# First layer of experts: gates applied to each expert's output in PSUM instead of to its input

## Chip, cores and metric

The program runs on the 8 cores of one Trainium2 chip, each core with two of the sixteen sequences; the cores exchange nothing. The metric is the device time of the slowest core, in microseconds (us). A matmul engine (PE, TensorE), a vector engine (DVE, VectorE), an activation engine (ACT, ScalarE), GpSimd (POOL) and a queue of DMA issues (SP, SyncE) work side by side and meet at semaphores.

## The reference

A "macaron" network of six layers on x (16, 256, 128), float32. Only the first kind of FFN, used in layers 1 and 3, bears on this case:

```
logits = flat @ router_w.T                       # E = 8 experts, D = 128, d_ff = 512
probs = softmax(logits)
topk_p, topk_i = top_k(probs, 2)
topk_w = topk_p / maximum(topk_p.sum(-1), 1e-09)
combine = zeros((T, E)).at[arange(T)[:, None], topk_i].add(topk_w)
out = 0
for e in range(E):
    out = out + square(relu(flat @ w_fc[e].T)) @ w_proj[e].T * combine[:, e:e + 1]
out = out + square(relu(flat @ shared_fc.T)) @ shared_proj.T
...
x = x + 0.5 * ffn0(layernorm(x));  x = x + attn0(layernorm(x));  x = x + 0.5 * ffn0(layernorm(x))
x = x + 0.5 * ffn1(layernorm(x));  x = x + attn1(layernorm(x));  x = x + 0.5 * ffn1(layernorm(x))
```

ffn1 has 64 small experts, of which 8 are taken, with silu. Every expert is computed for every token; the gate (combine) is zero for those that are not chosen.

## The kernel before

PHASES lists the six layers: F0, A0, F0, F1, A1, F1 (phases 0 to 5). Each phase handles the two sequences as items 0 and 1, one behind the other. Activations lie transposed, features on the 128 partitions and 256 tokens on the free axis (N = 256). Float32 products are made of three matmuls (`three`): each factor is split into a high part and a remainder (xthi and xtlo, w0hi and w0lo, hhi and hlo), and high*high, high*low and low*high are added in PSUM.

An F0 item is 18 units of work (NU0), two 128-row chunks of the hidden layer in each: units 0 and 1 belong to the shared expert, four units to each pair of experts behind it, two to each expert. For a unit, PE makes the up product (6 matmuls of 256 columns), ACT takes relu out of PSUM into r_f and squares it into h_f, POOL makes hhi, DVE makes hlo, and PE makes the down product (6 matmuls) five units later (LAG = 5). Five PSUM banks matter here: up products go round banks 0 to 2, the two accumulators (`acc_of`) share bank 3, bank 6 (MISC) serves the small work.

The gates enter before the hidden layer. As relu(sx)^2 = s^2 relu(x)^2 for s >= 0, the kernel multiplies the normalised x by the square root of the gate. `gate0` is the chain of 17 small DVE steps that makes the gates; `sqrt_of` takes the root on POOL between them, `gated_x` makes a gated copy xe of x for each expert on POOL (two instructions for each, one for each 128 tokens), `turn_xe` transposes the two copies of a pair on PE, `xe_hi_of` and `xe_lo_of` split them on ACT and DVE. The ups of units 2 to 17 then read xehi and xelo, so that they need the gates; the downs of all units add up in one accumulator, which `acc_out` copies to SBUF with ACT, and `turn_acc` transposes back.

Each engine's program is written out by hand, step by step: f0_item on each engine runs over the units c, and `prepare` puts the small work for the neighbouring items at given steps. Weights come in pieces of 384 KB through four stage buffers: SP waits until the piece four places back has been split, POOL makes the high part (`pieces_hi`), DVE the remainder (`piece_lo`). Twelve pieces carry the weights of F0 and are split during item 0 of phase 0, four those of A0 (item 1 of phase 0), eleven those of F1 (phase 2, every other one by ACT: BY_ACT).

## Time and profile before

| | |
|---|---|
| median of 3 runs | 424.36 us (423.67 to 425.22) |
| the profiled execution: its time | 424.17 us |
| its span (slowest core, first to last instruction) | 422.2 us |
| spans of the eight cores | 417.9 to 422.2 us |
| PE, PEld, DVE, ACT, POOL busy | 86, 76, 71, 67, 56 % |

The span is counted on the slowest core, core 7, and all rows below are of it. The time of the execution is 2 us above the span. The four F0 items are called items 1 to 4 from here on: 1 and 2 in phase 0, 3 and 4 in phase 2. Start times are us from the span's start. Busy shares are means over six layers whose limits differ; a group of instructions shows how long one took and how long its engine sat idle before it, and what ended that idle time.

### The profile page before, as it was taken

The numbers are of one execution on the slowest core, as the hardware profiler recorded it, in microseconds if no ns is written. First come the engines' busy times: TensorE is split into PE (matmuls) and PEld (weight loads), VectorE is DVE, ScalarE is ACT, GpSimd is POOL, SyncE is SP. The second block draws the span as 40 slices with busy tenths as digits, with TensorE's granted clock in tenths as the row PEclk, the third lists the DMA queues.
The fourth block names the chain that finished last, engine by engine and source line by source line (L and its number), as shares of the span: only waits on it lengthen the run. The fifth ranks groups of instructions, "written<-read, shape, count | busy, mean of one in ns | idle before, by whom it ended". The sixth has DMA issues, their size and how long they took to land.

```text
span 422.2 us, 8610 instructions; the slowest of 8 cores (417.9 to 422.2 us)
## 1 busy us (share of the span) xinstructions
PE 362.4 (86%) x2868; PEld 318.9 (76%) x2868; DVE 298.8 (71%) x882; ACT 284.0 (67%) x671; POOL 235.9 (56%) x351
## 2 busy tenths in 40 slices
PE   1386879999999978896997998999989989898996
PEld 1286868997776757795997987989756657797995
DVE  3678967947646573897699688674768876868753
ACT  1366567758878455883888666766778967676773
POOL 3899799924434346969873064235557751134053
PEclk9999999999999999997898999899969999999999
DMA  7626402100000000222110100000000000000000
GB/s 190 149 87 187 131 2 74 47 31 2 2 2 4 0 2 3 74 77 68 45 57 1 28 1 2 2 0 2 2 2 0 3 2 2 1 2 0 14 2 13
DMA packets 7853, 13.80 MB, mean 33 GB/s; under 512 B 1313, under 2 KB 4130, under 8 KB 7810
## 3 DMA queue, kind: packets, MB, share of 16 engines
q1 hardware_dynamic: 7810, 13.26, 11.4%
q8 instruction: 23, 0.38, 0.3%
q14 instruction: 20, 0.16, 0.1%
HBM read 12.99 MB, written 0.26 MB: 31 GB/s over the span
## 4 chain that ended last, share of the span: by engine, by line
PE 42%; POOL 20%; DVE 19%; issue 12%; ACT 4%; DMA 1%; SPq 0%; DVEq 0%; POOLq 0%; ACTq 0%
PE bank L1259 9%; PE bank L1260 8%; PE bank L1261 8%; POOL xe L593 7%; POOL hhi L606 7%; PE bank L1594 4%; DVE hlo L1085 3%; DVE h_f L1133 3%; PE bank L1617 3%; PE bank L1465 2%; POOL w0hi L572 2%; PE bank L1583 2%; DVE xn L942 2%; PE bank L1560 2%; DVE masked L1162 2%
## 5 line engine op out<-in xcount | busy, mean ns | idle before, releaser
L728 ACT ACTIVATE r_f<-bank 128x512 f32<-128x512 f32 (+1 forms) x140 | 82.2, 587 | 29.6 <-PE bank L1261 28.0
L1085 DVE TENSOR_TENSOR hlo<-h_f,hhi 128x512 fp32r<-128x512 f32 (+1 forms) x108 | 84.3, 794 | 13.0 <-POOL hhi L606 10.9
L666 POOL TENSOR_SCALAR probs<-probs,rsums 128x128 f32<-128x128 f32 (+1 forms) x128 | 51.1, 412 | 44.1 <-DVE rsums L1176 43.8
L609 POOL TENSOR_TENSOR hlo<-h_f,hhi 128x512 fp32r<-128x512 f32 x32 | 42.1, 1320 | 50.4 <-ACT hhi L744 50.4
L1133 DVE TENSOR_TENSOR h_f<-bank,r_f 128x512 f32<-128x512 f32 x64 | 43.9, 689 | 34.8 <-PE bank L1465 31.8
L826 ACT ACTIVATE probs<-masked,negmax 128x128 f32<-128x128 f32 (+1 forms) x128 | 53.5, 421 | 19.1 <-DVE negmax L1162 18.6
L744 ACT ACTIVATE hhi<-h_f 128x512 fp32r<-128x512 f32 (+1 forms) x68 | 42.0, 618 | 34.8 <-DVE h_f L1133 33.9
L606 POOL TENSOR_SCALAR hhi<-h_f 128x512 fp32r<-128x512 f32 x72 | 54.4, 762 | 14.6 <-ACT h_f L736 14.4
L1162 DVE CUSTOM_DVE_ANT_0 masked<-bank,consts 128x128 f32<-128x128 f32 (+1 forms) x128 | 36.0, 319 | 34.6 <-PE bank L1585 34.1
L736 ACT ACTIVATE h_f<-r_f 128x512 f32<-128x512 f32 x72 | 45.4, 632 | 5.5 <-DVE hlo L1085 3.9
L593 POOL TENSOR_SCALAR xe<-xn,gate 128x128 f32<-128x128 f32 x64 | 45.1, 715 | 2.1 <-DVE gate L1015 2.1
L1259 PE MATMUL bank<-xehi,w0hi 128*128 128x256 f32 x128 | 38.8, 303 | 7.8 <-DVE xelo L1078 5.3
L1259 PE MATMUL bank<-hhi,w0hi 128*128 128x256 f32 x144 | 43.0, 299 | 0.6 <-ACT acc_sb L693 0.6
L1259 PE MATMUL bank<-hhi,w1hi 128*128 128x256 f32 x132 | 42.1, 319 | 0.8 <-ACT acc_sb L693 0.8
L1260 PE MATMUL bank<-hlo,w0hi 128*128 128x256 f32 x144 | 41.2, 286 | 0.0
L1259 PE MATMUL bank<-xthi,w1hi 128*128 128x256 f32 x132 | 39.3, 298 | 2.1 <-DVE w1lo L917 2.1
L1261 PE MATMUL bank<-hhi,w0lo 128*128 128x256 f32 x144 | 41.1, 286 | 0.0
L1260 PE MATMUL bank<-xtlo,w1hi 128*128 128x256 f32 x132 | 38.0, 288 | 0.0
L1261 PE MATMUL bank<-xthi,w1lo 128*128 128x256 f32 x132 | 37.8, 286 | 0.0
L577 POOL TENSOR_TENSOR rstd<-var,nhalf 128x2 f32<-128x2 f32 x12 | 9.5, 792 | 50.5 <-DVE var L937 50.5
L1260 PE MATMUL bank<-hlo,w1hi 128*128 128x256 f32 x132 | 36.8, 279 | 0.0
L1261 PE MATMUL bank<-hhi,w1lo 128*128 128x256 f32 x132 | 36.8, 279 | 0.0
(162 smaller groups left out, 1072.2 us busy)
## 6 DMA issues: line engine op xcount, KB each, us to landing
stage<-in_w SPq DMA_DIRECT2D x23, 384.0 KB, 3.2
stage<-in_wqkv SPq DMA_DIRECT2D x4, 384.0 KB, 3.7
wout<-in_wout SPq DMA_DIRECT2D x1, 512.0 KB, 5.1
sel<-in_sel SPq DMA_DIRECT2D x1, 384.0 KB, 6.3
stage<-in_wa SPq DMA_DIRECT2D x1, 384.0 KB, 3.2
x<-in_x SPq DMA_DIRECT2D x2, 128.0 KB, 5.0
wo<-in_wo SPq DMA_DIRECT2D x1, 256.0 KB
out<-x SPq DMA_DIRECT2D x2, 128.0 KB, 2.2
```

What stands on the lines that cost most here:

```text
L593: ins = nc.gpsimd.tensor_scalar(xe[:, q % 2, e, j, :], xn[:, it, j, :], gate[:, it, j, 2 * q + e:2 * q + e + 1], 1.0, ALU.mult, ALU.mult)
L606: nc.gpsimd.tensor_scalar(hi, h, 1.0, 1.0, ALU.mult, ALU.mult).then_inc(hi_made.by(g), 1)
L666: ins = nc.gpsimd.tensor_scalar(p, p, rsums[:, u % PR, t:t + 1], 1.0, ALU.mult, ALU.mult)
L728: nc.scalar.activation(r_f[:, g % RR, 0:n], bank[g % UPB][:, 0:n], func).then_inc(act_made.by(g), 1)
L736: nc.scalar.activation(h_f[:, g % HR, :], r_f[:, g % RR, :], ACT.Square).then_inc(h_made.by(g), 1)
L826: ins = nc.scalar.activation(dst, src, ACT.Exp, bias=negmax[:, u % PR, t:t + 1], scale=-1.0, accum_out=sums[:, u % PR, t:t + 1])
L1085: nc.vector.tensor_tensor(hlo[:, g % RING, 0:n], h_f[:, g % HR, 0:n], hhi[:, g % RING, 0:n].bitcast(F32), ALU.subtract).then_inc(lo_made.b ...
L1133: ins = nc.vector.tensor_tensor(h, bank[gate_bank(ph, it, c)][:], r, ALU.mult)
L1162: ins = nc.vector.tensor_tensor_reduce(out=MASKEDS[a.kind][:, u % MASKED_BUFS, cols], in0=bank[u % 2][:, cols], in1=mask[:, cols], scale=- ...
L1259: nc.tensor.matmul(o, whi, vhi, start=start, stop=False)
L1260: nc.tensor.matmul(o, whi, vlo, start=False, stop=False)
L1261: return nc.tensor.matmul(o, wlo, vhi, start=False, stop=stop)
```

## The change

The ups of all units read the shared xthi and xtlo. Each expert's down product is a PSUM group of its own (9 groups for an item: the shared expert and 8 experts, two units in each), in half a bank, banks 3 and 4 in turn (`group_bank`, `down_of_group`). The gates are split in three bf16 parts by three more steps of `gate0` (20 in place of 17, without the root), transposed on PE (`turn_cw`), copied to gt0 by ACT (`cwt_of`) and spread over the 128 partitions by one-hot matmuls (`spread`, 2 for a pair of experts, bf16, 256 columns) into bank 5. ACT copies the spread gates of a pair to gs in SBUF (`spread_copy`, 128x512). DVE multiplies each expert's group by its gates into gated (`gated_of`, 128x256), and copies group 0 to acc_sb; POOL adds each gated group to acc_sb (`sum_of_group`, 128x256). Eight of these sums replace the copy `acc_out` of an F0 item.

Nine groups end later than one accumulator did, so that in the item behind an F0 item all small work of `prepare` comes one step later (`since`). The gates of the very first item are made during units 0 to 4 (START_GATES) and transposed at unit 5; before, they were made ahead of unit 2. ACT makes the high parts of 5 of the 12 pieces of F0's weights. Behind A0, three ups in place of two are made within the attention (A_UPS). F1's first units use two banks in place of three for their spread gates. Two small DMAs, of ident_b and sel0, are issued behind the second half of x, ahead of the fifth piece.

```diff
-A_UPS = {"A0": (18, 20), "A1": (18, 20, 21)}
+GROUPS = 1 + E0
+BEHIND_F0 = 1
+START_GATES = {0: (1, 2, 3, 4), 1: (5, 6, 7, 8, 9), 2: (10, 11, 12, 13), 3: (14, 15, 16, 17), 4: (18, 19, 20)}
+TURN_GATES = {"F0": 0, "F1": 0, "A": 1, "start": 5}
+GATED = {2 * k + LAG + 2: k for k in range(GROUPS)}
+SPREAD = {4 * q + LAG + 2: q for q in range(PAIRS)}
+SPREAD_COPY = {4 * q + LAG + 2: q for q in range(PAIRS)}
+A_UPS = {"A0": (18, 20, 21), "A1": (18, 20, 21)}
...
+        BY_ACT = [i for i in range(*P0) if i in (0, 2, 5, 8, 11)] + [i for i in range(*P1) if (i - P1[0]) % 2 == 0]
...
-                for j in range(BT):
-                    ins = nc.gpsimd.tensor_scalar(xe[:, q % 2, e, j, :], xn[:, it, j, :],
-                                                  gate[:, it, j, 2 * q + e:2 * q + e + 1], 1.0, ALU.mult, ALU.mult)
...
+            def sum_of_group(ph, it, k):
+
+                pool.wait_ge(gated_done.sem, gated_done.at(ph, it, k + 1))
+                if k > 1:
+                    pool.wait_ge(acc_summed.sem, acc_summed.at(ph, it, k - 1))
+                nc.gpsimd.tensor_tensor(acc_sb[:, it, :], acc_sb[:, it, :], gated[:, k % 2, :],
+                                        ALU.add).then_inc(acc_summed.sem, 1)
...
+            def spread_copy(ph, it, q):
+
+                act.wait_ge(spread_done.sem, spread_done.at(ph, it, q + 1))
...
+                nc.scalar.activation(gs[:, q % 2, :], bank[SPREAD_BANK][:], ACT.Copy).then_inc(spread_copied.sem, 1)
...
+            def gated_of(ph, it, k):
+
+                dve.wait_ge(down_done.sem, down_done.at(ph, it, 2 * k + 2))
+                b = bank[group_bank(ph, it, k)]
+                if k == 0:
...
+                    nc.vector.tensor_copy(acc_sb[:, it, :], b[:, 0:N]).then_inc(gated_done.sem, 1)
+                    return
+                e = (k - 1) % 2
+                dve.wait_ge(spread_copied.sem, spread_copied.at(ph, it, (k - 1) // 2 + 1))
...
+                nc.vector.tensor_tensor(gated[:, k % 2, :], b[:, 0:N], gs[:, (k - 1) // 2 % 2, N * e:N * e + N],
+                                        ALU.mult).then_inc(gated_done.sem, 1)
...
+                for e in range(2):
+                    mm = nc.tensor.matmul(bank[SPREAD_BANK][:, N * e:N * e + N], sel0[:, 2 * q + e, :], gt0[:, it, :],
+                                          start=True, stop=True)
+                mm.then_inc(spread_done.sem, 1)
...
+            def down_of_group(ph, it, c):
+                k, s = c // 2, slot(ph, it, c)
+                if c % 2 == 0:
...
+                    elif gated_done.past(ph, it, k - 1):
+                        pe.wait_ge(gated_done.sem, gated_done.at(ph, it, k - 1))
...
-                    if c < SHU:
-                        if ph == 0 or it:
-                            up_of_tokens(ph, it, c)
-                    else:
-                        q, n = divmod(c - SHU, PAIR_UNITS)
-                        if n == 0:
-                            pe.wait_ge(xe_lo.sem, xe_lo.at(ph, it, q + 1))
-                        e = n // (PAIR_UNITS // 2)
-                        up(ph, it, c, w0hi, w0lo, [(xehi[:, q % 2, e, :], xelo[:, q % 2, e, :])] * 2)
+                    if ph == 0 or it or c >= len(A_UPS["A0"]):
+                        up_of_tokens(ph, it, c)
```

Three places of the engines' orders. First PE, at unit 2 of the first item of the program: the last shared up and the transposes of the gated copies xe with the first gated up behind them. Before:

```order
L1260 MATMUL bank<-xtlo,w0hi 128x256
L1261 MATMUL bank<-xthi,w0lo 128x256
L1305 MATMUL bank<-consts,xe 128x128 [waits xe_ready]
L1305 MATMUL bank<-consts,xe 128x128 x3
L1259 MATMUL bank<-xehi,w0hi 128x256 [waits xe_lo,w_lo]
L1260 MATMUL bank<-xelo,w0hi 128x256
```

The same place now:

```order
L1320 MATMUL bank<-xtlo,w0hi 128x256
L1321 MATMUL bank<-xthi,w0lo 128x256
L1319 MATMUL bank<-xthi,w0hi 128x256 [waits w_lo]
L1320 MATMUL bank<-xtlo,w0hi 128x256
L1321 MATMUL bank<-xthi,w0lo 128x256
```

Unit 2 waits for its weights alone; the transposes and the wait for xe_lo are gone.

Second POOL, from its first piece of weights in the first item. Before (xe are the gated copies, hhi the high part of a unit):

```order
L582 TENSOR_TENSOR g_sq<-g_w,phalf 128x4 [waits gate_dve]
L593 TENSOR_SCALAR xe<-xn,gate 128x128 [waits gate_dve]
L593 TENSOR_SCALAR xe<-xn,gate 128x128
L593 TENSOR_SCALAR xe<-xn,gate 128x128 [waits gate_dve]
L593 TENSOR_SCALAR xe<-xn,gate 128x128 x3
L606 TENSOR_SCALAR hhi<-h_f 128x512 [waits h_by_act]
L593 TENSOR_SCALAR xe<-xn,gate 128x128 x2
L606 TENSOR_SCALAR hhi<-h_f 128x512 [waits h_by_act]
```

Now, at unit 9 of the same item, where the sums of the groups have begun:

```order
L623 TENSOR_SCALAR w0hi<-stage 128x768 [waits dma_stage1]
L635 TENSOR_TENSOR acc_sb<-acc_sb,gated 128x256 [waits gated_done]
L647 TENSOR_SCALAR hhi<-h_f 128x512 [waits down_done,h_by_act] x2
L623 TENSOR_SCALAR w0hi<-stage 128x768 [waits dma_stage2]
L635 TENSOR_TENSOR acc_sb<-acc_sb,gated 128x256 [waits acc_summed,gated_done]
L647 TENSOR_SCALAR hhi<-h_f 128x512 [waits down_done,h_by_act] x2
```

The eight copies that stood ahead of or between the first two hhi are gone; from unit 9 on, every second hhi stands behind a sum that waits for DVE.

Third DVE and ACT at the start. Before, DVE had the gates' steps between the first two pieces of weights (w0lo):

```order
L917 TENSOR_TENSOR w0lo<-stage,w0hi 128x768 [waits w_hi]
L977 TENSOR_REDUCE g_l<-bank 128x16 [waits logits]
L979 TENSOR_REDUCE g_s<-g_l 128x2 [waits logits_read]
L981 TENSOR_TENSOR g_e<-g_l,g_s 128x16 [waits gate_dve]
L917 TENSOR_TENSOR w0lo<-stage,w0hi 128x768 [waits w_hi]
```

Now all four pieces stand ahead of the first step:

```order
L954 TENSOR_TENSOR w0lo<-stage,w0hi 128x768 [waits w_hi_by_act]
L954 TENSOR_TENSOR w0lo<-stage,w0hi 128x768 [waits w_hi]
L954 TENSOR_TENSOR w0lo<-stage,w0hi 128x768 [waits w_hi_by_act]
L954 TENSOR_TENSOR w0lo<-stage,w0hi 128x768 [waits w_hi]
L1016 TENSOR_REDUCE g_l<-bank 128x16 [waits logits]
L1018 TENSOR_REDUCE g_s<-g_l 128x2 [waits logits_read]
L1020 TENSOR_TENSOR g_e<-g_l,g_s 128x16 [waits gate_dve]
```

ACT's exponential g_x waits for g_e, and stands ahead of ACT's first relu (r_f) before and now; two pieces of weights stand ahead of it now.

## Rows read from the trace of the kernel before

**Rows 1.** The page: chain that ended last, by engine and by line.

```profile
PE 42%; POOL 20%; DVE 19%; issue 12%; ACT 4%; DMA 1%; SPq 0%; DVEq 0%; POOLq 0%; ACTq 0%
PE bank L1259 9%; PE bank L1260 8%; PE bank L1261 8%; POOL xe L593 7%; POOL hhi L606 7%; PE bank L1594 4%; DVE hlo L1085 3%; DVE h_f L1133 3%; PE bank L1617 3%; PE bank L1465 2%; POOL w0hi L572 2%; PE bank L1583 2%; DVE xn L942 2%; PE bank L1560 2%; DVE masked L1162 2%
```

**Rows 2.** Windows, F0 items: length; busy PE, PEld, DVE, ACT, POOL; clock; DMA; GB/s.

```profile
11.88:54.97 43.09, 29.22 (x208) 27.35 (x208) 34.94 (x79) 23.94 (x42) 37.70 (x44) 1.00 0.49 132
54.97:88.00 33.03, 29.49 (x239) 28.26 (x240) 25.81 (x37) 24.47 (x44) 31.22 (x42) 1.00 0.16 49
157.97:191.58 33.61, 28.81 (x234) 27.48 (x234) 24.42 (x54) 24.86 (x46) 25.77 (x36) 1.00 0.16 48
191.58:229.35 37.77, 31.65 (x237) 30.68 (x237) 30.74 (x56) 28.46 (x50) 29.62 (x41) 0.91 0.16 48
```

**Rows 3.** Timeline, PE: start, us, what; in brackets the idle time before.

```profile
18.96 1.12 PE L1305 MATMUL bank<-consts,xe 128*128 128x128 f32 x4 [4.80 <-POOL xe L593]
21.58 0.55 PE L1259 MATMUL bank<-xehi,w0hi 128*128 128x256 f32 x1 [1.50 <-DVE xelo L1078]
...
29.97 0.28 PE L1259 MATMUL bank<-hhi,w0hi 128*128 128x256 f32 x1
30.09 0.28 PE L1260 MATMUL bank<-hlo,w0hi 128*128 128x256 f32 x1
...
159.74 2.29 PE L1560 MATMUL bank<-wout,ot 128*128 128x128 f32 x19
...
194.51 0.66 PE L1305 MATMUL bank<-consts,xe 128*128 128x128 f32 x4 [3.56 <-POOL xe L593]
```

**Rows 4.** Timeline, ACT: relu of unit 2 in phase 0; of units 1 and 2 in phase 2.

```profile
23.23 0.60 ACT L728 ACTIVATE r_f<-bank 128x512 f32<-128x512 f32 x1 [2.52 <-PE bank L1261]
...
157.97 0.59 ACT L728 ACTIVATE r_f<-bank 128x512 f32<-128x512 f32 x1
...
164.89 0.60 ACT L728 ACTIVATE r_f<-bank 128x512 f32<-128x512 f32 x1 [0.75 <-PE bank L1261]
```

**Rows 5.** Groups by line: count, busy us, mean ns, idle before and releaser.

```profile
L1085 DVE TENSOR_TENSOR hlo<-h_f,hhi 128x512 fp32r<-128x512 f32 x104 | 82.7, 808 | 13.0 <-POOL hhi L606 10.9 <-ACT hhi L744 2.1
L606 POOL TENSOR_SCALAR hhi<-h_f 128x512 fp32r<-128x512 f32 x72 | 54.4, 762 | 14.6 <-ACT h_f L736 14.4
L593 POOL TENSOR_SCALAR xe<-xn,gate 128x128 f32<-128x128 f32 x64 | 45.1, 715 | 2.1 <-DVE gate L1015 2.1
L609 POOL TENSOR_TENSOR hlo<-h_f,hhi 128x512 fp32r<-128x512 f32 x32 | 42.1, 1320 | 50.4 <-ACT hhi L744 50.4
L917 DVE TENSOR_TENSOR w0lo<-stage,w0hi 128x768 fp32r<-128x768 f32 x12 | 12.9, 1085 | 3.1 <-POOL w0hi L572 3.1
L1078 DVE TENSOR_TENSOR xelo<-bank,xehi 128x512 fp32r<-128x512 f32 x16 | 10.9, 680 | 3.7 <-ACT xehi L718 3.7
L718 ACT ACTIVATE xehi<-bank 128x512 fp32r<-128x512 f32 x16 | 9.5, 595 | 14.2 <-PE bank L1305 14.2
L957 DVE SCALAR_TENSOR_TENSOR x<-bank,x 128x256 f32<-128x256 f32 x8 | 3.4, 419 | 3.8 <-PE bank L1322 3.8
```

**Rows 6.** Timeline, DVE and POOL: one remainder beside a high part; later four remainders in a row.

```profile
30.37 1.36 DVE L917 TENSOR_TENSOR w0lo<-stage,w0hi 128x768 fp32r<-128x768 f32 x1 [0.73 <-POOL w0hi L572]
30.30 0.63 POOL L606 TENSOR_SCALAR hhi<-h_f 128x512 fp32r<-128x512 f32 x1
229.52 2.49 DVE L1085 TENSOR_TENSOR hlo<-h_f,hhi 128x512 fp32r<-128x512 f32 x4
```

**Rows 7.** Timeline, DVE: first w0lo, then an item's last hlo, items 1 to 3.

```profile
9.13 0.95 DVE L917 TENSOR_TENSOR w0lo<-stage,w0hi 128x768 fp32r<-128x768 f32 x1
...
56.07 0.85 DVE L1085 TENSOR_TENSOR hlo<-h_f,hhi 128x512 fp32r<-128x512 f32 x1 [1.13 <-POOL hhi L606]
...
88.83 0.69 DVE L1085 TENSOR_TENSOR hlo<-h_f,hhi 128x512 fp32r<-128x512 f32 x1 [0.52 <-POOL hhi L606]
...
195.08 2.33 DVE L1085 TENSOR_TENSOR hlo<-h_f,hhi 128x512 fp32r<-128x512 f32 x2 [0.86 <-POOL hhi L606]
```

More of the change, by code:

```diff
@@ L303, in build @@
         rstd = place("rstd", [P, BT], F32)
-        phalf = place("phalf", [P, 2 * BT], F32)
         nhalf = place("nhalf", [P, BT], F32)
-        gate = place("gate", [P, 2, BT, E0], F32)
+        gt0 = place("gt0", [3 * E0, 2, N], BF16)
         shared = {"byte": at["byte"]}
@@ L381, in build @@
         GATES = (4, 5, 7)
+        SPREAD_BANK = 5
+        gate_banks, before_in = {}, {}
+        for q, kind in enumerate(PHASES):
+            if kind == "F1":
+                last = {}
+                for i in range(BATCHES):
+                    for c in range(1, NU1):
+                        b = (5, 7)[c % 2] if PHASES[q - 1] == "F0" and i == 0 and c <= 4 else GATES[(c + 1 + 16 * i) % 3]
+                        gate_banks[q, i, c] = b
+                        before_in[q, i, c] = last.get(b)
+                        last[b] = q, i, c
         def acc_of(it):
@@ L636, in ffn_item @@
                     parts_of_unit(ph, it, c)
+                if PHASES[ph] == "F0" and not is_ffn(nxt):
+                    for k in (6, 7, 8):
+                        sum_of_group(ph, it, k)
             def attention_item(ph, it):
@@ L1092, in prepare @@
                     y_of(prv[0], ATTENTION[PHASES[prv[0]]], 1)
+                group = gated_group(ph, it, c)
+                if group:
+                    gated_of(*group)
+                if (ph, it) == (0, 0):
+                    for k in START_GATES.get(c, ()):
+                        gate0(0, 0, k)
+                c = since(ph, it, c)
                 if c == X_ADD and is_ffn(prv):
@@ L1119, in f0_item @@
                 lo_of(ph, it, NU0 - 1)
+                if not is_ffn(following(ph, it)):
+                    for k in (6, 7, 8):
+                        gated_of(ph, it, k)
                 tail(ph, it)
@@ L1410, in tail @@
                     if n < LAG:
+                        if PHASES[ph] == "F0" and NU0 + n in SPREAD:
+                            spread(ph, it, SPREAD[NU0 + n])
                         down(ph, it, UNITS[PHASES[ph]] - LAG + n)
@@ L1733 @@
     sel[:, 16, :] = np.eye(P)
+    for e in range(E0):
+        for part in range(3):
+            sel[part * E0 + e, 17 + e, :] = 1
     import ml_dtypes
-    sel = sel.reshape(P, 17 * P).astype(ml_dtypes.bfloat16)
+    sel = sel.reshape(P, (17 + E0) * P).astype(ml_dtypes.bfloat16)
     arrays = {
```

304 lines of the change are left out of this document (167 added, 137 removed), and 4 rows, old and new, of the table GATE_DVE.

## The prediction, made before the changed kernel was run

> **What bounds the kernel now.** I read the page's chain first [rows 1]. PE's matmuls are the largest part, but POOL has 20% of the chain, and two groups carry it: the gated copies xe (7%) and the high parts hhi (7%). A chain runs through an engine that is not the busiest only where others wait for it, so I looked for the places. The copies exist in F0 alone, so I took windows over its four items [rows 2]. They last 43.09, 33.03, 33.61 and 37.77 us, 147.5 in all. In item 1 POOL is busy 37.70 of 43.09 us and DVE 34.94, PE 29.22; in item 2 POOL is busy 31.22 of 33.03. In item 4 DVE leads with 30.74 of 37.77, PE has 31.65. No engine is full in all four, so each item is a queue of one engine plus waits.
>
> The timeline gives the waits [rows 3, 4]. In item 1 PE stands 4.80 us for the first xe and 1.50 us more for xelo; relu of unit 2 comes at 23.23. In item 3, relu of unit 1 is at 157.97 and of unit 2 at 164.89, since unit 2 needs gates, copies, transposes and split. At the seam to item 4 PE waits 3.56 us for xe, and the granted clock of item 4 is 0.91 in the mean, where the other three show 1.00 [rows 2]: a part of item 4 ran at 1.2 GHz, behind this stand. A pure PE pace is far off: matmuls of 256 columns follow each other at 0.12 us [rows 3], so a unit of 12 takes 1.44 us and 18 units 25.9.
>
> The other fact is that POOL and DVE slow each other. Of w0lo that begins at 30.37 beside a hhi that ends at 30.93 the record shows 1.36 us, and its mean is 1.085 [rows 5, 6]. Four hlo in a row with POOL idle take 2.49 us, 0.62 each, where the mean of hlo is 0.808 [rows 5, 6]. xe shows 0.715 us for 128 columns and hhi 0.762 for 512 [rows 5], so most of an xe is waiting as well.
>
> The Trainium skill (SBUF — State Buffer, section "Who interferes with whom") says that a DVE instruction with two SBUF inputs and a GpSimd instruction that reads SBUF exclude each other for the whole instruction. The w0lo above agrees. It speaks against this change, as each new sum on POOL reads SBUF beside hlo's two inputs; by it the copies' place at the port is taken again and the third case below holds.
>
> **The change, part by part.** Counts are for the whole program, with 4 items.
>
> *POOL.* Removed: 64 xe, 45.1 us [rows 5], and 4 roots. Added: 32 sums of 128x256 with two inputs. The nearest row is POOL's own subtraction of 512 columns, 1.320 us [rows 5], so 0.66 for half the columns; with waiting like that of hhi, some 0.3 more, 0.95. So 30 us are added (21 at the low end), and POOL loses at least 15. It also loses 5 of 12 weight pieces to ACT.
>
> *PE.* Removed: 64 transposes. Added: 32 spread matmuls of 256 columns, 0.12 each, and 8 small transposes, about 1.5 us for an item with all small work. The product count stays. No gain or loss by itself.
>
> *ACT.* 16 copies of 128x512 out of PSUM (xehi, 0.595 [rows 5]) become 16 of the same size (gs). Four acc copies go, four small gt0 copies come. The five weight pieces go on ACT in item 1, under 1 us each by their size against 512 columns at 0.595, 4.5 in all; ACT has 23.94 busy of 43.09 there [rows 2], so they are hidden, and would cost 4.5 if it were full.
>
> *DVE.* Removed: 16 xelo at 0.680 [rows 5]. Added: 36 operations of 256 columns out of PSUM, for which I take the 0.419 of x's addition [rows 5]. That is +15.1 less 10.9, +4.2 us, and three more small steps in each of 4 gate chains, under 1 us for an item. DVE is the engine that gets more.
>
> *Item 1.* All four first pieces now stand ahead of the gate steps on DVE. From 9.13 [rows 7] four at about 1 us end at 13.2, so that ACT's exponential and with it relu of unit 0 start near 14.2, some 2.3 us later than 11.88. Further on nothing waits for gates until their transposes at unit 5, whose wait on PE is hidden while DVE has pieces and remainders to do. DVE then sets the end: 34.94 less 2.7 (four xelo) plus 2.5 (six groups) plus 0.8 (steps) is 35.5. What idles? Every sum waits for DVE's product at its step, and the hhi behind the sum waits for it, so DVE, through with its one remainder, can come up short. A sum and a hhi are 0.66 + 0.61, the remainder 0.62 and half of the time a piece or a gate step more; I take 0.3 us for each group, 1.8 here. The item lasts 37.3 in place of 43.09: gain 5.8.
>
> *Item 2.* POOL 31.22 less 16 xe (11.4) plus 8 sums at 0.95 (7.6) is 27.4; DVE 25.81 less 2.7 plus 9 groups (3.8) is 26.9; PE 25.9 plus 1.5 is 27.4. Three engines end alike; with 9 waits of 0.3 it is 30.1. Gain 2.9. Below is 27.4, above no gain.
>
> *Into A0.* Three groups and three sums come behind the last unit, and x's addition comes one step later (add_step 1). The last sum ends about 1.4 us behind the last down (0.42 + 0.95), while PE still has a V product and the first scores. I count nothing; uncovered it costs 1.4.
>
> *Item 3.* PE is busy with A0's output product until 162.0 (the row at 159.74) [rows 3]; ACT's gt0 copy waits for the transposes behind it, so relu of unit 2 comes near 163.4, not 164.89. Then DVE: 24.42 less 2.7, plus 2.5 and 0.8, is 25.0, which begins near 162.4 and with 1.8 of waits ends the item at 189.2 in place of 191.58. Gain 2.4.
>
> *Item 4.* The wait of 3.56 us and the slow clock behind it go. DVE: 30.74 less 2.7 plus 3.8 is 31.8, with 9 waits 34.5. Gain 3.3. PE alone would allow 27.4.
>
> *F1 behind it.* The first units use two banks for their gates, DVE has three groups more (1.3), and the small work is one step later. Cover: PE sets the pace there. I count 1.0 lost, with 0 to 2 as bounds.
>
> DVE's busy times hold its own waits behind POOL, and POOL's time shrinks by 15 to 24 us; I take 1.5 us back for that over the four items. The sum is 5.8 + 2.9 + 2.4 + 3.3 + 1.5 - 1.0 = 14.9 us. Against the profiled execution's 424.17 this is 409.3; the median of the runs, 424.36, gives 409.5. I say 409.3.
>
> **The rivals.** *PE's pace.* If the waits of 0.3 don't exist and DVE's instructions fall to what they take alone (0.62 for hlo in place of 0.808 is 3.4 us an item), PE sets all four items: 31 us for item 1 with its late start, 27.4 for items 2 and 4, 4.4 + 24.5 for item 3, 114.7 in place of 147.5. With F1's 1.0 that is 31.8 saved, 392.4. For it: PE stood at the gates in three items [rows 3, 4]. Against: DVE is busy 30.74 us in item 4 without this.
>
> *Only the gates' waits go.* POOL and DVE stay tied at SBUF, a sum blocks a remainder as a copy did, and items 2 and 4 keep their length. Items 1 and 3 gain 8.2, F1 costs 1.0: 417.0. For it: POOL busy 31.22 of 33.03 in item 2, mostly waiting [rows 2, 5], and w0lo at 1.36. Against: 64 instructions become 32.
>
> *Slower: each sum stops three engines.* A down of a new group waits for the product two groups back, the sum waits for that product, the next hhi waits behind the sum. If DVE has nothing else meanwhile, it stands for a whole sum and hhi, 1.3 us, at each of 32 sums, and PE, at most two steps ahead, stands too. That is 1.0 more than I counted, 32 in all: 441. It turns the sign once a sum costs 0.3 + 14.9/32, about 0.77 us. Against: in items 1 and 4, DVE has 12 and 6 pieces and a gate chain to do in between; in item 2, four pieces.
>
> **How the numbers follow.** The forecast has a chance of 0.53 (its own range 404 to 414), PE's pace 0.12, only the gates' waits 0.27, slower 0.05, and 0.03 for a result near no change, where small losses in A0 and F1 (1.4 and 2) and the late start eat what items 1 and 3 gain. Differences under 0.3% (1.3 us) can't be told from none here. The range goes from half way to PE's pace, 400, to 418, past the third case: about 0.82. Faster 0.92, same 0.03, slower 0.05.
>
> **What would show it.** Relu of unit 0 near 14 and of unit 2 in item 1 before 18 (was 23.23); item 2 begins near 49; relu of unit 2 in item 3 only 1 to 2 us after A0's product ends; no clock drop at the seam to item 4; POOL's sums at 0.66 to 0.95 us; DVE over 90% busy in items 1 and 4. I am wrong if DVE shows long idle times behind hhi with the sums in front (then slower or no gain), if the mean of hlo falls toward 0.65 (then toward 392), or if PE waits at its groups' banks.

## The result, and the profile after

| | before | after |
|---|---|---|
| median on the same chip | 424.27 us (423.67 to 425.22, 4 runs) | 437.11 us (436.55 to 438.83, 4 runs) |
| span of the profiled execution | 422.2 us | 435.6 us |
| mean granted clock of the eight cores | 0.963 to 0.980 | 0.940 to 0.968 |

The ratio is 1.0307 [1.0272, 1.0342]: the changed kernel is 3.1% slower. I had forecast 409.3 us, with 0.05 for this side. In several of the experiments below some executions had one die at a lower granted clock; where I say "undisturbed", the number is the mean of the others.

First the page of the changed kernel: the chain that ended last, then groups by line (count, busy us, mean ns, idle before and releaser).

```profile
PE 45%; DVE 22%; issue 16%; POOL 9%; ACT 5%; DMA 2%; SPq 1%; DVEq 0%; POOLq 0%; ACTq 0%
L1142 DVE TENSOR_TENSOR hlo<-h_f,hhi 128x512 fp32r<-128x512 f32 (+1 forms) x108 | 82.9, 769 | 18.7 <-POOL hhi L647 16.6
L1319 PE MATMUL bank<-hhi,w0hi 128*128 128x256 f32 x144 | 46.3, 321 | 19.8 <-DVE gated L1131 17.4
L647 POOL TENSOR_SCALAR hhi<-h_f 128x512 fp32r<-128x512 f32 x72 | 52.0, 732 | 23.5 <-ACT h_f L770 23.5
L635 POOL TENSOR_TENSOR acc_sb<-acc_sb,gated 128x256 f32<-128x256 f32 x32 | 29.5, 922 | 57.4 <-DVE gated L1131 56.3
```

Against [rows 1] POOL has gone from 20% of the chain to 9%, just what the change was to do, and the kernel is slower all the same. The last row says why POOL is no longer busy: before 30 of its 32 sums it stands, 56.3 us in all, for DVE's product. hhi (762 to 732 ns) and hlo (808 to 783, for the 104 of 512 columns; the 769 above counts four of 256 columns with them) each got a little shorter [rows 5], but DVE now waits 16.6 us for hhi (10.9 in [rows 5]) and PE 17.4 us for the products, a wait that did not exist.

The windows over the same stretches as [rows 2] (items 1 to 4), with the same columns; the last is the first item of F1:

```profile
15.01:55.32 40.31, 26.96 (x190) 24.63 (x190) 32.88 (x87) 25.26 (x46) 21.93 (x27) 0.87 0.45 125
55.32:92.50 37.18, 31.68 (x237) 29.16 (x236) 25.34 (x42) 24.53 (x42) 25.05 (x32) 0.95 0.16 43
164.09:199.37 35.28, 29.68 (x225) 27.50 (x224) 27.06 (x67) 24.71 (x46) 17.87 (x24) 0.95 0.19 53
199.37:239.31 39.94, 32.53 (x231) 30.10 (x229) 31.02 (x59) 29.14 (x49) 24.03 (x31) 0.91 0.14 39
239.31:278.82 39.51, 34.16 (x254) 31.80 (x255) 29.55 (x66) 23.34 (x40) 16.37 (x17) 0.89 0.03 8
```

No engine fills any item: DVE, which I had over 90%, has 82% of item 1 and 78% of item 4. And the clock is lower in the first three items (0.87, 0.95, 0.95), which had 1.00 before; item 4 has 0.91 as before. For the comparison of many kernels I use one ruler, the starts of the relus: item 1 and item 2 (to its last relu), from there to item 3's first relu, item 3 from its unit 1 (the 2.64 us between its first two relus are in no column and the same in both kernels), item 4, and the first item of F1. All are read on the slowest core of the profiled execution.

| us | first relu | item 1 | item 2 | into A0 and through | item 3 | item 4 | F1, first item |
|---|---|---|---|---|---|---|---|
| before | 11.88 | 43.09 | 31.45 | 68.91 | 33.61 | 37.77 | 36.56 |
| after | 15.01 | 40.31 | 34.77 | 71.36 | 35.28 | 39.94 | 39.51 |

Only item 1 is shorter, and what it gains (2.78) it had lost ahead of its first relu (3.13).

The place to see the mechanism is the end of item 2. Timeline of the changed kernel, two sums with all that POOL and DVE do between them, then PE's two waits:

```profile
84.47 0.63 POOL L647 TENSOR_SCALAR hhi<-h_f 128x512 fp32r<-128x512 f32 x1
86.92 1.11 POOL L635 TENSOR_TENSOR acc_sb<-acc_sb,gated 128x256 f32<-128x256 f32 x1 [1.82 <-DVE gated L1131]
88.01 1.19 POOL L647 TENSOR_SCALAR hhi<-h_f 128x512 fp32r<-128x512 f32 x2
90.17 1.11 POOL L635 TENSOR_TENSOR acc_sb<-acc_sb,gated 128x256 f32<-128x256 f32 x1 [0.96 <-DVE gated L1131]
...
86.43 0.41 DVE L1131 TENSOR_TENSOR gated<-bank,gs 128x256 f32<-128x256 f32 x1
86.76 0.68 DVE L1142 TENSOR_TENSOR hlo<-h_f,hhi 128x512 fp32r<-128x512 f32 x1
88.66 1.09 DVE L1142 TENSOR_TENSOR hlo<-h_f,hhi 128x512 fp32r<-128x512 f32 x1 [1.22 <-POOL hhi L647]
89.67 0.41 DVE L1131 TENSOR_TENSOR gated<-bank,gs 128x256 f32<-128x256 f32 x1
...
86.98 0.35 PE L1319 MATMUL bank<-hhi,w0hi 128*128 128x256 f32 x1 [1.51 <-DVE gated L1131]
90.23 0.35 PE L1319 MATMUL bank<-hhi,w0hi 128*128 128x256 f32 x1 [0.18 <-DVE gated L1131]
```

Read it as a ring. DVE's product ends at 86.84, POOL's sum begins at 86.92, takes 1.11, the hhi behind it comes at 88.01, and DVE, idle for 1.22 us, gets its hlo started at 88.66. Only behind that hlo stands the next product, at 89.67, for which the next sum waits. The next sum is at 90.17: the ring turns in 3.25 us for two units, where PE needs 2 x 1.44. Each engine shows idle time, and each waits for another in the ring. This is the bare turn. Where a piece of weights stands on POOL between the two hhi, the turn is longer: the one before it, from the sum at 82.00 to the sum at 86.92, took 4.92 us, and in it DVE stood for the high part of the piece:

```profile
84.55 1.36 DVE L954 TENSOR_TENSOR wqkv_lo<-stage,wqkv_hi 128x768 fp32r<-128x768 f32 x1 [2.03 <-POOL wqkv_hi L623]
```

### The profile page after: what moved, and what is told of

Its sections match the earlier page's. It is cut to its first block, busy times and chain, and to the rows that moved or that the text cites. A ratio compares the mean times of both kernels' runs of the same rounds, so it can differ in the third digit from the quotient of the medians.

```text
span 435.6 us, 8625 instructions; the slowest of 8 cores (429.0 to 435.6 us)
## 1 busy us (share of the span) xinstructions
PE 371.0 (85%) x2844; PEld 322.0 (74%) x2844; DVE 304.1 (70%) x922; ACT 288.7 (66%) x676; POOL 205.7 (47%) x309
## 4 chain that ended last, share of the span: by engine, by line
PE 45%; DVE 22%; issue 16%; POOL 9%; ACT 5%; DMA 2%; SPq 1%; DVEq 0%; POOLq 0%; ACTq 0%
PE bank L1319 10%; PE bank L1320 9%; PE bank L1321 9%; POOL hhi L647 4%; DVE hlo L1142 4%; PE bank L1686 4%; DVE h_f L1198 3%; PE bank L1709 3%; PE bank L1556 2%; PE bank L1675 2%; DMA stage<-in_w 2%; DVE xn L979 2%; PE bank L1652 2%; DVE masked L1227 2%; PE bank L1677 2%
## 5 line engine op out<-in xcount | busy, mean ns | idle before, releaser
L1142 DVE TENSOR_TENSOR hlo<-h_f,hhi 128x512 fp32r<-128x512 f32 (+1 forms) x108 | 82.9, 769 | 18.7 <-POOL hhi L647 16.6
L778 ACT ACTIVATE hhi<-h_f 128x512 fp32r<-128x512 f32 (+1 forms) x68 | 42.0, 618 | 35.5 <-DVE h_f L1198 34.9
L1319 PE MATMUL bank<-hhi,w0hi 128*128 128x256 f32 x144 | 46.3, 321 | 19.8 <-DVE gated L1131 17.4
L647 POOL TENSOR_SCALAR hhi<-h_f 128x512 fp32r<-128x512 f32 x72 | 52.0, 732 | 23.5 <-ACT h_f L770 23.5
L635 POOL TENSOR_TENSOR acc_sb<-acc_sb,gated 128x256 f32<-128x256 f32 x32 | 29.5, 922 | 57.4 <-DVE gated L1131 56.3
L1319 PEld LDWEIGHTS bank<-hhi,w0hi 128*128 128x128 f32 x144 | 29.6, 206 | 26.1 <-DVE hlo L1142 13.8
L1319 PE MATMUL bank<-xthi,w0hi 128*128 128x256 f32 x144 | 44.9, 312 | 1.7 <-ACT r_f L762 1.7
L1320 PE MATMUL bank<-xtlo,w0hi 128*128 128x256 f32 x144 | 43.1, 299 | 0.0
L1320 PE MATMUL bank<-hlo,w0hi 128*128 128x256 f32 x144 | 43.0, 299 | 0.0
L1321 PE MATMUL bank<-xthi,w0lo 128*128 128x256 f32 x144 | 42.9, 298 | 0.0
L1321 PE MATMUL bank<-hhi,w0lo 128*128 128x256 f32 x144 | 42.8, 298 | 0.0
```

The source lines that it names most:

```text
L647: nc.gpsimd.tensor_scalar(hi, h, 1.0, 1.0, ALU.mult, ALU.mult).then_inc(hi_made.by(g), 1)
L1142: nc.vector.tensor_tensor(hlo[:, g % RING, 0:n], h_f[:, g % HR, 0:n], hhi[:, g % RING, 0:n].bitcast(F32), ALU.subtract).then_inc(lo_made.b ...
L1319: nc.tensor.matmul(o, whi, vhi, start=start, stop=False)
L1320: nc.tensor.matmul(o, whi, vlo, start=False, stop=False)
L1321: return nc.tensor.matmul(o, wlo, vhi, start=False, stop=stop)
```

## The experiments

Every kernel is the changed one with the edit shown, and its ratio is to the kernel before on the same chip. The items of all of them:

| us | first relu | item 1 | item 2 | into A0 | item 3 | item 4 | F1 |
|---|---|---|---|---|---|---|---|
| three banks | 14.79 | 39.59 | 34.48 | 73.52 | 32.88 | 41.30 | 41.26 |
| sum behind hhi | 14.74 | 40.66 | 32.79 | 70.93 | 35.12 | 35.73 | 39.91 |
| both | 14.83 | 39.86 | 33.56 | 70.78 | 32.90 | 37.85 | 40.33 |
| no sums | 14.97 | 37.73 | 28.81 | 70.92 | 33.20 | 33.72 | 36.94 |
| small sums | 14.80 | 39.27 | 31.21 | 70.94 | 35.20 | 33.83 | 39.89 |
| free sums | 15.04 | 40.19 | 30.28 | 72.57 | 34.86 | 33.46 | 40.25 |
| late sums | 14.94 | 39.51 | 31.89 | 70.92 | 34.29 | 35.75 | 39.15 |
| sums on DVE | 15.07 | 38.76 | 29.74 | 70.91 | 34.77 | 33.78 | 39.67 |
| gates first | 11.53 | 39.81 | 34.83 | 71.35 | 36.52 | 37.97 | 39.80 |
| seam | 14.62 | 40.06 | 34.76 | 70.68 | 35.30 | 40.23 | 37.37 |
| all three repairs | 11.61 | 39.42 | 29.52 | 70.38 | 33.88 | 35.14 | 39.93 |

**Banks or ring?** PE's wait of 17.4 us stands at the bank of the group two back. Is it the banks, or only where the ring's delay surfaces?

*Three banks.*

```
-            return 3 + gated_done.at(ph, it, k) % 2
+            return GROUP_BANKS[it][k]
+        GROUP_BANKS = ((4, 7, 3, 4, 7, 3, 4, 7, 3), (4, 7, 3, 4, 7, 3, 4, 3, 4))
```

> The groups' down products go round three PSUM banks (3, 4, 7) in place of two; at the end of an item before A0 or F1 the last four groups keep to banks 3 and 4. Nothing else is changed. Theory BANKS (PE stands because a group may begin only when DVE has read the group two back; the rows name 17.4 us of such waits before the first matmul of a group, on the changed kernel's slowest core): most of that goes, 12 to 17 us, so 420 to 425. Theory RING (DVE waits for a high part that stands behind a sum on POOL, and the sum waits for DVE's product; PE's wait is only where this shows): PE runs one group further ahead and stands elsewhere, within 4 us of 437.

Measured: 446.42 us, ratio 1.0524 [1.0483, 1.0565]. PE's wait for a product falls from 17.4 to 1.7 us, and 5.5 us of waits for DVE's hlo come up in the same place. Item 3 is 2.4 us shorter (32.88 to 33.68 on all eight cores, 35.26 to 35.49 in the changed kernel), but item 4 is longer on all of them (40.36 to 41.30, where it was 39.55 to 39.94), A0 and F1 take longer in the mean too, and the whole gains nothing. In each execution some cores had a clock of 0.88 to 0.90 and spans near 444 us; why this kernel has them each time, no run shows. In the profiled one two of eight:

```profile
core 0: 444.6 us, clock 0.888
core 2: 433.5 us, clock 0.945
core 5: 437.9 us, clock 0.942
```

The other six, 433.5 to 437.9, are where the changed kernel's slower cores are. The wait at the banks is not the loss: taken away, it comes back elsewhere.

*Sum behind hhi.*

```
                     pieces_hi(ph, it, c)
-                    group = gated_group(ph, it, c)
-                    if group and group[2]:
-                        sum_of_group(*group)
...
                     parts_of_unit(ph, it, c)
+                    group = gated_group(ph, it, c)
+                    if group and group[2]:
+                        sum_of_group(*group)
```

> POOL makes a unit's high part first and adds the group behind it, two banks as in the changed kernel. Theory RING: the high part no longer waits for DVE's product, DVE's remainders come earlier and with them the products; 8 us or more off, 429 or less. Theory BANKS: PE still may not begin a group before the product two back; the product stands in DVE's queue behind the same remainder, so 3 us at most, 434 to 437.

Measured: 432.52 us, 1.0202 [1.0170, 1.0235]. One hhi less behind the sum gives 4.5 us; POOL's wait for the products falls from 56.3 to 41.5 us, and DVE's for hhi from 16.6 to 3.0. This lies between the two ranges that I gave, so it bears the ring out in part only: PE's wait at the banks is still 16.9 us.

*Both together.*

> Both cures together: three banks, and the sum behind the high part. BANKS: as three banks alone, 420 to 425. RING: as the sum behind alone. If both are links of one loop, the two cures together give more than their sum: 410 to 418, below the kernel before (424).

Measured: 432.18 us, 1.0197 [1.0155, 1.0239], the same as without the third bank.

*No sums.* All 32 sums and the waits on them are left out; the shared expert's group alone reaches the output.

> Leaves out the 32 sums on POOL: only the shared expert's group reaches the output, the experts' gated groups are made and dropped. All products, groups, spreads and copies stay. It gives the price of the sums, with their waits. If the sums and what they hold up are the whole loss, it comes to about 409 as the forecast had without their waits (400 to 412); theory BANKS: 425 to 434, since DVE's product still holds PE's banks; theory RING: under 420.

Measured: 418.01 us, 0.9870 [0.9807, 0.9932]. The sums cost 1.0307 less 0.9870, 18.5 us of 424.3, or 0.58 us each (with 2.6 us to either side by the interval of the kernel without sums alone). Windows of the kernel without sums: item 1, item 2 to its last relu and then to the end of its stretch in [rows 2], items 3 and 4:

```profile
14.97:52.70 37.73, 27.78 (x190) 25.71 (x190) 32.06 (x88) 25.48 (x46) 19.12 (x24) 0.91 0.49 132
52.70:81.51 28.81, 27.38 (x220) 25.68 (x219) 24.04 (x42) 23.32 (x40) 18.89 (x22) 1.00 0.19 55
52.70:83.09 30.39, 28.96 (x234) 27.26 (x233) 24.73 (x43) 24.56 (x42) 19.67 (x23) 1.00 0.18 53
155.08:188.28 33.20, 28.58 (x225) 26.31 (x224) 26.80 (x68) 24.69 (x46) 17.64 (x22) 0.99 0.20 60
188.28:222.00 33.72, 30.30 (x232) 28.12 (x232) 29.67 (x62) 28.77 (x48) 17.17 (x21) 0.96 0.14 43
```

In item 2 PE is busy 27.38 of 28.81 us at a clock of 1.00: there PE sets the pace.

**Order or load?** A sum can cost because POOL stands at it until the product comes (order), or because it takes time on POOL and at the memory (load). One kernel keeps the waits and takes nearly all of the load away, the other keeps the load and takes the waits away; in both, only the shared expert's group reaches the whole output.

```
-                nc.gpsimd.tensor_tensor(acc_sb[:, it, :], acc_sb[:, it, :], gated[:, k % 2, :],
+                nc.gpsimd.tensor_tensor(acc_sb[:, it, 0:8], acc_sb[:, it, 0:8], gated[:, k % 2, 0:8],
```

> The changed kernel, its 32 sums over only 8 of the 256 columns: they keep their place, their waits and everybody's waits for them, but lose their 0.92 us of GpSimd and nearly all of what they read and write in SBUF. Left out: the other 248 columns of the sum over the experts, so only the shared expert reaches the output there. ORDER theory (the loss is GpSimd standing at the sum until VectorE's product comes, with the high parts behind it): most of the 19 us that the sums cost stay, about 430 to 435, and the wait for the product stays near 56 us. LOAD theory (the loss is the sums' own time on GpSimd and at the memory): about 419 to 422.

```
-                pool.wait_ge(gated_done.sem, gated_done.at(ph, it, k + 1))
-                nc.gpsimd.tensor_tensor(acc_sb[:, it, :], acc_sb[:, it, :], gated[:, k % 2, :],
+                nc.gpsimd.tensor_tensor(other[:], other[:], other[:],
```

> The changed kernel with 32 sums of the same kind on GpSimd in the same places, but on data of their own (128x224, all that was free, so some 0.8 us each) and waiting for nobody; nobody waits for them. Left out: the sum over the experts, so only the shared expert reaches the output. ORDER theory: as without sums, 418 to 421. LOAD theory: 431 or more.

Measured: small sums 429.36 us, 1.0107 [1.0083, 1.0131]; free sums 427.63 us, 1.0070 [1.0043, 1.0098]. POOL's sums in the two (group rows):

```profile
L635 POOL TENSOR_TENSOR acc_sb<-acc_sb,gated 128x8 f32<-128x8 f32 x32 | 12.4, 387 | 63.2 <-DVE gated L1131 63.2
```

```profile
L637 POOL TENSOR_TENSOR other<-other 128x224 f32<-128x224 f32 x32 | 24.2, 756 | 0.3
```

Neither theory had it alone. From no sums the waits alone add 1.0107 less 0.9870, 10.0 us; the load alone 1.0070 less 0.9870, 8.5 us. From the other end, the changed kernel less the one is 8.5 and less the other 10.0: the two add up to the 18.5. Each of the two prices holds the uncertainty of the kernel without sums, some 3 us; the small sums still take 387 ns each, and the free ones are 224 columns wide and not 256, so the cut between order and load is a rough one.

**Can the order be bought back?** The same complete sums, two units later on POOL:

```
+for k in range(1, GROUPS):
+    SUMS.setdefault(min(2 * k + LAG + 4, 22), []).append(k)
...
-                    group = gated_group(ph, it, c)
-                    if group and group[2]:
+                    for group in sums_at(ph, it, c):
                         sum_of_group(*group)
```

> The changed kernel with the same 32 sums, complete, each two units later in GpSimd's order (group k at unit 2k+8, the last two of an item at unit 22, where VectorE has long made the product). ORDER theory: the wait of GpSimd for the product falls from 56.3 to under 15 us and the whole comes to 421 to 427. LOAD theory: 432 to 437 whatever the place.

Measured: 429.3 us undisturbed (429.00 and 429.63), 1.0105 of 424.86. POOL's wait before the sums falls from 56.3 to 23.2 us, not to under 15:

```profile
L650 POOL TENSOR_TENSOR acc_sb<-acc_sb,gated 128x256 f32<-128x256 f32 x32 | 30.8, 961 | 23.2 <-DVE gated L1145 23.2
```

That is 8.6 us, nearly the order's 10.0; my 421 to 427 left the load out. The free sums cost nearly the same in either place (1.0070, and 1.0090 below), so it is the wait that was bought back and not a better place for the load.

**What is the load?** Free sums behind the high part instead of ahead of it:

> As the kernel with 32 independent GpSimd sums (427.6; the sum over the experts left out), but each behind the unit's high part instead of ahead of it. Is the load of 9.6 us that they cost DELAY (0.8 us ahead of a high part that the low part and TensorE wait for) or MEMORY (the sum and VectorE's operations slow each other wherever it stands)? DELAY: 419 to 423. MEMORY: 426 to 428, with the high part's mean still near 0.86 us.

Measured: 428.2 us undisturbed (428.12 and 428.30), 1.0090 of 424.39, beside 1.0070 in the other place. That a high part comes late isn't it. (The mean of hhi fell from 860 to 799 ns here; for this answer I had expected it to stay near 860.) So the sums go to DVE:

```
-                pool.wait_ge(gated_done.sem, gated_done.at(ph, it, k + 1))
-                nc.gpsimd.tensor_tensor(acc_sb[:, it, :], acc_sb[:, it, :], gated[:, k % 2, :],
+                dve.wait_ge(gated_done.sem, gated_done.at(ph, it, k + 1))
+                nc.vector.tensor_tensor(acc_sb[:, it, :], acc_sb[:, it, :], gated[:, k % 2, :],
```

> The changed kernel, complete, with its 32 sums on VectorE instead of GpSimd, each behind the low part that follows the product. GpSimd then has neither the sums nor the wait for the product, as in the kernel without sums (418.0), and VectorE has 32 more instructions of some 0.42 us (the row of its other 128x256 sum), 13.4 us. If VectorE has room at these places (it is busy some 70% of the items): 420 to 424. If each stands on the way from high part to low part to product of TensorE: 431. That GpSimd's part in it costs what the runs so far say (9.5 us of order and 9.6 us of load) gives the lower end.

Measured: 425.9 us undisturbed (425.18 and 426.67), 1.0036 of 424.39, a little over what I gave it.

```profile
L1136 DVE TENSOR_TENSOR hlo<-h_f,hhi 128x512 fp32r<-128x512 f32 (+1 forms) x108 | 79.9, 741 | 4.2 <-POOL hhi L639 2.1 <-ACT hhi L764 2.1
L1125 DVE TENSOR_TENSOR acc_sb<-acc_sb,gated 128x256 f32<-128x256 f32 x32 | 18.9, 591 | 0.1
```

DVE's wait for POOL's hhi falls from 16.6 to 2.1 us, and POOL is out of the ring. Still the sums cost 7.0 us against none: a load stays whichever engine has it, here with 18.9 us of DVE's own time in it. In the timeline 18 of DVE's sums take 0.41 or 0.42 us, 12 take 0.82 to 1.04, and two in a row take 0.94 together; on POOL, in the changed kernel, 14 take 0.72 to 0.75 and 16 take 1.10 to 1.12, among the long ones that at 86.92 above, beside an hlo. What a short one does to DVE (the same small gate step in two places, the second beside a sum; then the sum):

```profile
25.79 0.17 DVE L1056 TENSOR_TENSOR g_e<-g_l,g_parts 128x16 f32<-128x16 f32 x1
...
53.59 0.73 DVE L1056 TENSOR_TENSOR g_e<-g_l,g_parts 128x16 f32<-128x16 f32 x1
...
53.55 0.73 POOL L635 TENSOR_TENSOR acc_sb<-acc_sb,gated 128x256 f32<-128x256 f32 x1 [2.73 <-DVE gated L1131]
```

The step of 16 elements lasts until the sum's end at 54.28, 0.73 us for 0.17. So in these rows, where both instructions have two inputs in SBUF, one engine holds the other up to the end of its instruction. This is the rule that the prediction cites from the Trainium skill (SBUF — State Buffer, "Who interferes with whom"), and these rows agree with it. What all such stands add up to in the kernel, no run shows by itself.

Part of the load goes with TensorE's clock. One execution gives a span and a clock for each of eight cores, so kernels can be compared at a like clock. One core each of: before, changed, no sums, free sums:

```profile
core 1: 420.8 us, clock 0.966
```

```profile
core 7: 429.0 us, clock 0.968
```

```profile
core 4: 414.5 us, clock 0.969
```

```profile
core 5: 419.2 us, clock 0.970
```

Single cores at one clock differ by 3 to 4 us, so the means over all cores on record with a clock of 0.966 to 0.972 are safer: before 421.8 (53 cores), changed 429.7 (4), no sums 415.1 (7), free sums 421.0 (11). At a like clock the change costs 7.9 us instead of 13, all sums together 14.6 instead of 18.5, and the load 5.9 instead of 8.5. The remaining 3 to 5 us go with the clock. That is a comparison, not an experiment: no run sets the clock.

That the clock by itself lengthens a stretch is plain in one execution of the changed kernel. F1's first item, with the same instructions, on cores 7, 3 and 2:

```profile
238.06:274.85 36.79, 31.47 (x260) 29.42 (x261) 29.49 (x66) 23.28 (x41) 16.35 (x17) 1.00 0.04 9
239.66:277.70 38.04, 32.70 (x260) 30.64 (x261) 29.50 (x66) 23.35 (x41) 16.36 (x17) 0.96 0.03 8
239.31:278.82 39.51, 34.16 (x254) 31.80 (x255) 29.55 (x66) 23.34 (x40) 16.37 (x17) 0.89 0.03 8
```

Without sums this item takes 35.5 us on six cores, at 1.00, and 37 on the two others, at 0.96. Which cores lose the clock, and where, differs within one kernel, so one core's stretch alone proves little: with the free sums A0 takes 70.96 to 71.03 us on five cores and 72.50 to 72.57 on three, and without any sums, with start and seam mended, it still takes 71.96 in place of 70.39 on one core of eight.

**The other terms.** The first item's gates ahead of its first unit:

```
-TURN_GATES = {"F0": 0, "F1": 0, "A": 1, "start": 5}
+TURN_GATES = {"F0": 0, "F1": 0, "A": 1, "start": 3}
...
-            for i in range(STAGES):
-                piece_lo(i)
+            piece_lo(0)
+            for k in range(1, gate_dve.per["F0"] + 1):
+                gate0(0, 0, k)
+                if k in (2, 10, 20):
+                    piece_lo({2: 1, 10: 2, 20: 3}[k])
```

> The changed kernel with one thing undone: the first item's 20 gate operations run on VectorE before its first unit again, one after the other with the four low pieces put between them as before the change, and their three parts are transposed at unit 3 in place of unit 5. START theory (the 7.24 us in which TensorE waits at unit 5, and the half clock after it, are lost time): first item 4 to 6 us shorter than 40.31 from its first relu, first relu up to 3 us later, whole about 434. If the wait only fills time in which the weights' pieces set the pace anyway (BOUND BY PIECES): 436 to 439, with the same waits moved to the low pieces.

Measured: 434.44 us, 1.0220 [1.0195, 1.0245], 3.7 us less than the changed kernel by ratios. What it shortens is this, on DVE, PE and ACT of the changed kernel (PE's wait for the gates falls from 7.24 to 2.38 us, and item 1's clock rises from 0.87 to 0.96):

```profile
14.26 0.18 DVE L1016 TENSOR_REDUCE g_l<-bank 128x16 f32<-128x32 f32 x1
25.99 0.17 DVE L1058 CAST g_parts<-g_e 128x16 bf16<-128x16 f32 x1
26.22 0.39 PE L1377 MATMUL bank<-ident_b,g_parts 128*24 128x128 bf16 x2 [7.24 <-DVE g_parts L1058]
29.51 0.60 ACT L762 ACTIVATE r_f<-bank 128x512 f32<-128x512 f32 x1 [1.97 <-PE bank L1321]
```

But I expected the first relu later and the item shorter, and it was the reverse: the first relu comes 3.5 us earlier (11.53), the item is 0.5 shorter. ACT's exponential stands ahead of the first relu, and it waits for DVE's first gate steps.

The last pair's spread at unit 17:

```
-SPREAD = {4 * q + LAG + 2: q for q in range(PAIRS)}
-SPREAD_COPY = {4 * q + LAG + 2: q for q in range(PAIRS)}
+SPREAD = {min(4 * q + LAG + 2, NU0 - 1): q for q in range(PAIRS)}
+SPREAD_COPY = {min(4 * q + LAG + 2, NU0 - 1): q for q in range(PAIRS)}
```

> The changed kernel with the last pair of gates spread and copied at unit 17 of each item instead of one step later; ahead of the first attention ScalarE then doesn't wait at that copy (2.32 us) before the first query and key copies. Expected: from the last relu ahead of the attention to the item behind it 70.0 to 70.6 in place of 71.36 (before the change 68.91), and nothing else moves: 435.5 to 436.5 in all.

Measured: 434.90 us, 1.0252 [1.0229, 1.0275], 2.3 us less. The way into A0 gives 0.68; it was this stand of ACT ahead of the first query and key copies:

```profile
93.67 0.60 ACT L753 ACTIVATE gs<-bank 128x512 f32<-128x512 f32 x1 [2.32 <-PE bank L1357]
```

I had expected nothing beyond it. F1's first item shows 37.37 for 39.51, at a clock of 0.95 instead of 0.89, but over the eight cores it is 37.09 to 38.09 beside 36.79 to 39.51, in the mean 0.5 us; where the rest of the 2.3 is, I can't say.

Five pieces' high parts back on POOL:

```
-        BY_ACT = [i for i in range(*P0) if i in (0, 2, 5, 8, 11)] + [i for i in range(*P1) if (i - P1[0]) % 2 == 0]
+        BY_ACT = [i for i in range(*P1) if (i - P1[0]) % 2 == 0]
```

> The changed kernel with one part undone: the high parts of five pieces of the first layer's weights are made by GpSimd again, as before the change, instead of ScalarE. If their move was worth what the forecast took (GpSimd's work in the first item was ahead of everybody): GpSimd has five pieces of some 1.3 us more beside its sums, and the first item is 2 to 5 us longer, 439 to 442. If ScalarE's five copies only took the place of GpSimd's idle time: 436 to 438.

One undisturbed execution of five: 437.95 us, 1.0306 of 424.96. By that time the move is worth nothing, but the cores show that it is worth something. On the six cores of the profiled execution with a clock of 0.952 to 0.961 item 1 takes 41.59 to 42.90 us, where the changed kernel's eight have 39.58 to 40.45, and item 2 takes 35.43 to 36.30 for 34.73 to 35.17. One of them (core 5), item 1:

```profile
15.30:57.05 41.75, 29.35 (x190) 27.25 (x190) 33.77 (x87) 23.47 (x44) 23.39 (x30) 0.96 0.41 117
```

Over all executions the cores above 0.93 have a mean span of 436.0 us beside 433.2 in the changed kernel, at the same mean clock of 0.957. So the move to ACT is worth some 2 to 3 us.

**Do the terms add?** All three repairs in a complete kernel, and the two small ones without sums:

> The changed kernel, complete, with the three repairs together: sums on VectorE, the first item's gates ahead of its first unit, the last pair's spread at unit 17. If they add: the time with the sums on VectorE less 2.7 us less 1 us, so 416 to 421 where that one comes to 420 to 424, and faster than the kernel before (424.4).

Measured: 421.56 us (421.23 to 421.66), 0.9935 [0.9912, 0.9957]. This complete kernel is faster than the changed one and, by 0.65%, than the one before; it is a little over the 416 to 421 that I gave. Adding ratios gives 1.0036 - 0.0087 - 0.0055 = 0.9894, so 1.7 us are missing.

> The kernel without sums (418.0; only the shared expert reaches the output) with the two other repairs: the first item's gates ahead of its first unit (2.7 us in the whole kernel) and the last pair's spread at unit 17 (2.2 us). If the three misses of the forecast are separate terms that add: 413.1, say 411.5 to 415, within 4 us of the 409.3 that was forecast, so that sums, start and seam are 24 of the 27.8 us between forecast and result. If they share one cause (a granted clock that has recovered without the sums already): 416 to 418.

Measured: 415.08 us, 0.9765 [0.9742, 0.9788], 1.6 us above what adding gives (0.9728). The kernel's time is that of its slowest core; three cores of the one profiled execution, the same program in each:

```profile
core 2: 404.3 us, clock 0.983
...
core 6: 413.6 us, clock 0.963
core 7: 407.2 us, clock 0.983
```

On core 2 item 2 takes the same 28.26 us as on core 6, but the way through A0 takes 70.39 in place of 71.96 (clock 1.00 and 0.98), and all that comes behind F1's first item 154.3 in place of 157.0 (0.99 and 0.97). Of the 9.3 us between them 1.3 lie ahead of the first relu; the rest lies in stretches where core 6 shows the lower clock or in item 1.

## Why the prediction was wrong

The rival that I gave 0.05 is what happened: "each sum stops three engines", 441 us against 437.1. I had written down its ring (down, product two back, sum, next hhi) and then did not walk it in time.

**The step that failed** is the price of a sum, "I take 0.3 us for each group": 30 groups and 9 us in the sum. It is 0.58 us for each of 32, 18.5 us. The 0.3 happens to be the size of one half, the order (10.0 us). The load, against which I had set the 15 us of work that POOL loses, costs 8.5 more. POOL's busy time is no cover: what the sum delays is DVE's stream through the memory, and part of the rest goes with PE's clock. The threshold in my own rival, 0.77 us for a sum, was not even reached. The sign turned at less, since a second step failed by more: the gains beside the sums. I took the busy time of each item's leading engine as the item's length.

- *What is left without sums.* My working without its 9 us of waits is 400.3 us. The kernel without sums runs at 418.0, and at 415.1 with start and seam mended too. So 17.7 of the 27.8 us between forecast and result are not the sums' price, and 14.8 are none of the terms that I repaired. The ruler, on the slowest cores, finds 16.9 of the 17.7, here:

| gain, us | item 1's end | item 2 | into A0 | item 3 | item 4 | F1 | contention | sum |
|---|---|---|---|---|---|---|---|---|
| forecast, without its waits | 7.6 | 5.6 | 0 | 4.2 | 6.0 | -1.0 | 1.5 | 23.9 |
| kernel without sums | 2.3 | 2.6 | -2.0 | 0.4 | 4.1 | -0.4 | in the items | 7.0 |

- *The late start.* I wrote that relu of unit 0 comes 2.3 us later (it was 3.13) and then let item 1 end at 49.2 all the same; DVE's pieces and remainders don't begin earlier for it. "Whose wait on PE is hidden" was wrong: PE stands 7.24 us at unit 5, and its clock in item 1 is 0.87. Item 2 began at 55.32, and at 52.70 without sums, for the 47.4 that my working gives without them.
- *Item 1's POOL work.* The pieces' move to ACT, on which a part of the fall of POOL's 37.70 us rested, is worth 2 to 3 us. POOL's busy time in the item fell to 21.93, and the item became 2.78 shorter.
- *Item 2 and item 4.* 2.9 and 3.3 of gain became 3.3 and 2.2 of loss. Without sums they gain 2.6 and 4.1, where my working without waits has 5.6 and 6.0, so the sums beyond the 2.7 us of waits that I gave each item explain 3.2 of 6.2 and 3.6 of 5.5 us of the miss, and not all of it. In item 2, PE was to be busy 27.4 us and was busy 28.96 of 30.39 without sums. The bare ring needs DVE to have nothing else to do, and item 2 with its four pieces is where DVE has least.
- *Item 3.* Relu of unit 2 came 5.11 us behind that of unit 1 in place of 6.92 [rows 4], as forecast; the item was 1.67 longer. Without sums it was 0.4 shorter and not 4.2.
- *Into A0.* Taken as nothing, 2.45 in fact. The sums have 0.44 of it. It was not the late sum that I bounded (1.4) but ACT's copy of the last spread, 0.68, which I did not look for. Without sums and with the seam mended 1.5 are left, on every core that keeps a clock of 1.00 (70.38 for 68.91). They arise within the first 21 us of A0. There PE stands 1.47 us for DVE's softmax work behind xn of the next FFN, which comes a step later than before; no run moves it back, so this cause is not shown.
- *Clock.* "The slow clock behind it go" failed for item 4: it shows 0.91 as before, though PE has no stand of 3.56 us at its seam now. Without sums it is 0.96.
- *F1 behind it.* 1.0 forecast, 0 to 2 as bounds: 2.95, and 0.4 without sums, both on cores with a lower clock than 1.00.
- *Given back by less contention*, 1.5 us: hlo's mean fell by 25 ns, 2.6 us over its 104, but on an engine that waits for hhi sooner than it runs out of time.

**What held.** POOL's sum at 922 ns, where I had 0.95; the product at 414 ns, where I had 0.419; relu of unit 2 in item 1 at 17.31, before 18; relu of unit 2 in item 3 right behind A0's product. The sign that I named for the slower case, DVE idle behind hhi and PE waiting at its groups' banks, is what the page shows. The prices of these two instructions were good to 3%; what the instructions do to each other was not.

**What stays open.** The 14.8 us between 400.3 and 415.1: the leading engine's busy time was my floor for each item, and none of the items got down to it. The table says in which items they lie, not why. A part is clock: the best core of the kernel without sums, with start and seam mended, has a span of 404.3 us and the slowest 413.6. How much of the load is the two engines at SBUF and how much the clock I read only from cores at a like clock, not from a run that sets the clock.
